# Operands that TensorE turned in a decoder layer are laid out turned in the host-side wrapper

## The diff under test

x also arrives as `x_cols` (each batch turned), the context turned and doubled, the mask turned, doubled and as bytes, Wq, Wk and their biases with columns in the order of the stacks, and every other weight that is used turned arrives turned. The units `xT`, `xwT`, `maskT`, `ctxT`, `wT`, `wdT` go, with their banks and ScalarE copies, and so do VectorE's column copies. DMA now writes `xT` and `ctxT` for each batch. In their place stand three casts of the rounded weights on GpSimd at the `tern` units and three byte casts of the mask on VectorE. The load of Wk and both biases are issued from ScalarE's queue. ORDER loses the letters of the units that went and is otherwise kept, but for the x letters of the loads (placed a little earlier or later) and the `maskin` unit, which takes the place of a load letter near the start.

```diff
     def crossing():
-        return [Unit("xwT", 0, n, "act") for n in range(4)] + [Unit("maskT", 0, 0, "act")]
+        return [Unit("maskin", 0, 0)]
 
     def weights():
-        units = [Unit("abs", 0, n) for n in range(3)] + [Unit("wsum", 0, 0, "dve")]
-        for n in range(2):
-            units += [Unit("tern", 0, n)] + [Unit("wT", 0, (n, d, f), "act") for d in range(CC) for f in range(FH)]
-        units += [Unit("tern", 0, 2)] + [Unit("wdT", 0, (o, f), "act") for o in range(CC) for f in range(FH)]
-        return units
+        return [Unit("abs", 0, n) for n in range(3)] + [Unit("wsum", 0, 0, "dve")] + [Unit("tern", 0, n) for n in range(3)]
...
         if b:
-            chains["r"] += [Unit("xT", b, (0, h), "act") for h in range(QC)]
             chains["r"] += projected(b, 0) + projected(b, 1) + [Unit("v", b, t, "dve") for t in range(0, TB, 2)]
...
+            def load_columns(b, h):
+                sp.dma_start(xT[:, h], xT_v[b, :, :, h * BANK:(h + 1) * BANK]).then_inc(x_loaded[h], 16)
+
+            load_columns(0, 0)
+            sp.dma_start(wq[:], Wq.rearrange("(c p) n -> p c n", p=P)).then_inc(kq_loaded[0], 16)
+            load_columns(0, 1)
...
                 if u.kind == "x_half":
 
-                    if half(u.b, u.idx) > QC:
-                        before = (u.b, 0) if u.idx else (u.b - 1, 1)
-                        sp.wait_ge(unit_ready, find["xT", before[0], (0, before[1])].ready)
-                    sp.dma_start(x_next[:], x_v[u.b, :, u.idx * TH:(u.idx + 1) * TH, :]).then_inc(x_loaded, 16)
+                    last_piece = max(n for n in range(NP) if pieces[n][2] == u.idx)
+                    sp.wait_ge(unit_ready, find["kq", u.b - 1, last_piece].ready)
+                    sp.wait_ge(unit_ready, find["v", u.b - 1, u.idx * TH + 2].ready)
+                    load_columns(u.b, u.idx)
...
+                if u.kind == "tern":
+                    n = u.idx
+                    pool.wait_ge(tern_ready, n + 1)
+                    pool.tensor_scalar((gateT, upT, downT)[n][:].rearrange("p c n -> p (c n)"), raw[n], -ROUND, 1.0, ALU.add, ALU.mult
+                                       ).then_inc(tern_cast, 1)
...
-                if kind == "xT":
-                    h = u.idx[1]
-                    if b == 0:
-                        if h == 0:
-                            stir(u, 13)
-                        pe.wait_ge(first_loaded[h], 16)
-                        mm = turn(u, [y[:, t, d * P:(d + 1) * P] for d in range(CC) for t in tiles(h)])
-                    else:
-                        pe.wait_ge(x_loaded, 16 * ((b - 1) * QC + h + 1))
-                        mm = turn(u, [x_next[:, i, d * P:(d + 1) * P] for d in range(CC) for i in range(TH)])
-                elif kind == "kq":
+                if kind == "kq":
                     t, e, h = pieces[u.idx]
                     if b == 0 and u.idx == 0:
-                        stir(u, 12)
+                        stir(u, 15)
                     if b == 0 and u.idx < 2:
-                        pe.wait_ge(columns_ready, u.idx + 1)
-                    pe.wait_ge(act_taken, find["xT", b, (0, h)].taken)
+                        pe.wait_ge(kq_loaded[1 - t], 16)
+                    pe.wait_ge(x_loaded[h], 16 * (b + 1))
...
-                elif kind == "wT":
-                    n, d, f = u.idx
-                    pe.wait_ge(tern_ready, n + 1)
-                    src = raw[n].rearrange("p (f d) -> p f d", f=FC)
-                    mm = turn_whole(u, [src[:, f * TH + i, d * P:(d + 1) * P] for i in range(TH)])
...
-            load_bias(act, bk_c, bk, bias_loaded[1])
+            act.dma_start(wk[:], Wk.rearrange("(c p) n -> p c n", p=P)).then_inc(kq_loaded[1], 16)
+            act.dma_start(bk_c[:], bk).then_inc(bias_loaded[1], 16)
+            act.dma_start(bq_c[:], bq).then_inc(bias_loaded[0], 16)
...
-            for dst, src, loaded in ((wk, xw[1], kq_loaded[1]), (wq, xw[0], kq_loaded[0])):
-                dve.wait_ge(loaded, 16)
-                for g in range(GE):
-                    for j in range(2):
-                        ins = dve.tensor_copy(
-                            dst[:].rearrange("p c (e g j d h) -> p (c e) g j d h", e=CC, g=GE, j=2, d=D)[:, :, g, j],
-                            src[:].rearrange("p c (e g h j d) -> p (c e) g j d h", e=CC, g=GE, j=2, d=D)[:, :, g, j])
-                ins.then_inc(columns_ready, 1)
...
-                if u.kind == "xwT" and u.idx == 0:
+                if u.kind == "maskin":
                     dve.wait_ge(mask_loaded, 16)
-                    dve.tensor_copy(mask_h, mask_raw).then_inc(mask_ready, 1)
+                    for dst, rows in ((maskT[four[0], :], four[0]), (q_mask[four[0], 1, :], four[0]), (q_mask[four[1], 0, :], four[1])):
+                        ins = dve.tensor_copy(dst, mask_raw[rows, :])
+                    ins.then_inc(mask_ready, 1)
```

More of the change, by code:

```diff
@@ L80 @@
+    "tvt"
 )
@@ L92, in bank, with decoder_layer @@
         return self.banks[0]
-def decoder_layer(nc, x, ctx, mask, Wq, bq, Wk, bk, Wv, bv, Wo, bo, Xq, Xk, Xv, Xo, Wgate, Wup, Wdown, out):
+def decoder_layer(nc, x, x_cols, ctx_cols, mask_cols, Wq, bq, Wk, bk, Wv, bv, Wo, bo, Xq, Xk, Xv, Xo, Wgate, Wup, Wdown, out):
     NB, T, C = x.shape
-    TK = ctx.shape[1]
+    TK = mask_cols.shape[0] // 2
     H = 16
     D = C // H
-    F = Wgate.shape[0]
+    F = Wgate.shape[1]
     TB, CC, FC = T // P, C // P, F // P
@@ L173, in crossing @@
     def crossing():
-        return [Unit("xwT", 0, n, "act") for n in range(4)] + [Unit("maskT", 0, 0, "act")]
+        return [Unit("maskin", 0, 0)]
     def weights():
-        units = [Unit("abs", 0, n) for n in range(3)] + [Unit("wsum", 0, 0, "dve")]
-        for n in range(2):
-            units += [Unit("tern", 0, n)] + [Unit("wT", 0, (n, d, f), "act") for d in range(CC) for f in range(FH)]
-        units += [Unit("tern", 0, 2)] + [Unit("wdT", 0, (o, f), "act") for o in range(CC) for f in range(FH)]
-        return units
+        return [Unit("abs", 0, n) for n in range(3)] + [Unit("wsum", 0, 0, "dve")] + [Unit("tern", 0, n) for n in range(3)]
     def context(b):
-        return ([Unit("ctxT", b, 0, "act")] + [Unit("k2", b, e, "dve") for e in range(CC)]
-                + [Unit("v2", b, 0, "dve")])
+        return [Unit("k2", b, e, "dve") for e in range(CC)] + [Unit("v2", b, 0, "dve")]
     def tiles(c):
@@ L247, in decoder_layer @@
     moves = [(g, h) for e in range(CC) for h in range(QC) for g in range(e * GE, (e + 1) * GE)]
-    first = [Unit("xT", 0, (0, 0), "act")] + [Unit("kq", 0, 0, "act")]
-    for n in range(1, NP):
+    first = []
+    for n in range(NP):
         first += [Unit("kq", 0, n, "act")]
-        first += [Unit("xT", 0, (0, 1), "act")] if n == 1 else []
         first += [Unit("v", 0, t, "dve") for t in tiles(n - SLOTS + 1)[::2]] if n in (SLOTS - 1, SLOTS) else []
@@ L432, in decoder_layer @@
         raw = [view(0, 4), view(4, 4), xt[:].rearrange("p t c -> p (t c)")]
[L433 to L436, removed]
+        mask_raw = view(8, 1, U8)[:, 0:T]
         scrap = turned[:].rearrange("p d q -> p (d q)").bitcast(BF16)
@@ L455, in sem @@
             return st.enter_context(nc.semaphore(name))
-        first_loaded, kq_loaded = [sem(f"first_loaded{h}") for h in range(QC)], [sem("q_loaded"), sem("k_loaded")]
+        x_loaded, kq_loaded = [sem(f"x_loaded{h}") for h in range(QC)], [sem("q_loaded"), sem("k_loaded")]
         bias_loaded = [sem("q_bias_loaded"), sem("k_bias_loaded")]
-        v_loaded, xw_loaded = sem("v_loaded"), [sem(f"xw_loaded{n}") for n in range(2)]
+        v_loaded, xw_loaded = sem("v_loaded"), [sem(f"xw_loaded{n}") for n in range(4)]
         wo_loaded, mask_loaded = sem("wo_loaded"), sem("mask_loaded")
@@ L527, in wait_normed @@
             engine.wait_ge(normed_late if is_late(b, r) else normed, find["apply", b, (r, i)].ready)
-        def load_bias(engine, dst, src, loaded):
-            for g in range(NG):
-                rows = slice(g % GE * P // GE, (g % GE + 1) * P // GE)
-                engine.dma_start(dst[rows, g // GE:g // GE + 1],
-                                 src[g * HG * D:(g + 1) * HG * D].rearrange("(h j d) -> j d h", j=2, d=D),
-                                 allow_slow_non_contiguous=True).then_inc(loaded, 16)
         def pieces_of(g, h):
@@ L566, in load_shift @@
                     sp.dma_start(row[:, i], shiftT[i * 32:i * 32 + HG * TH, m % 2, :]).then_inc(shift_loaded[m % 2], 16)
-            sp.dma_start(y[:, 0:TH, :], x_v[0, :, 0:TH, :]).then_inc(first_loaded[0], 16)
-            sp.dma_start(xw[1][:], Wk.rearrange("(c p) n -> p c n", p=P)).then_inc(kq_loaded[1], 16)
-            sp.dma_start(xw[0][:], Wq.rearrange("(c p) n -> p c n", p=P)).then_inc(kq_loaded[0], 16)
-            sp.dma_start(y[:, TH:TB, :], x_v[0, :, TH:TB, :]).then_inc(first_loaded[1], 16)
-            load_bias(sp, bq_c, bq, bias_loaded[0])
+            def load_columns(b, h):
[3 more added lines that the diff above has]
```

(91 more changed lines are left out.)

115 lines of the change are left out of this document (55 added, 60 removed).

## The computation

```python
def attn(x, Wq, bq, Wk, bk, Wv, bv, Wo, bo):
    q, k, v = (split_heads(x @ W + b) for W, b in ((Wq, bq), (Wk, bk), (Wv, bv)))
    att = jnp.einsum('bhqd,bhkd->bhqk', q, k) / jnp.sqrt(hd)
    att = jax.nn.softmax(jnp.where(tril, att, -jnp.inf), axis=-1)
    return merge(jnp.einsum('bhqk,bhkd->bhqd', att, v)) @ Wo + bo

def xattn(query, key, value, mask, w_q, w_k, w_v, w_o):
    Q, K, V = (split(jnp.einsum('bsd,ed->bse', a, w)) for a, w in ((query, w_q), (key, w_k), (value, w_v)))
    scores = jnp.where(mask, -1e9, jnp.einsum('bhqd,bhkd->bhqk', Q, K) / jnp.sqrt(D_K))
    return jnp.einsum('bsd,ed->bse', merge(jax.nn.softmax(scores, axis=-1) @ V), w_o)

def weight_quant(w):
    scale = 1.0 / jnp.clip(jnp.mean(jnp.abs(w)), 1e-05)
    return jnp.clip(jnp.round(w * scale), -1.0, 1.0) / scale

def bitlinear(x, w):
    return jnp.einsum('bsi,oi->bso', act_quant(x), weight_quant(w))

def ffn(x, w_gate, w_up, w_down):
    return bitlinear(jax.nn.silu(bitlinear(x, w_gate)) * bitlinear(x, w_up), w_down)

x = layernorm(x + attn(x, ...))
x = layernorm(x + xattn(x, ctx, ctx, mask, ...))
x = layernorm(x + ffn(x, ...))
```

## Baseline

| | before |
|---|---|
| time, median of 3 runs | 892.35 us (891.23 to 892.63) |
| span of the profiled execution, core 0 | 890.5 us |
| TensorE matmul busy | 831.7 us, 93% |
| VectorE busy | 676.6 us, 76% |
| ScalarE busy | 603.3 us, 68% |
| GpSimd busy | 381.8 us, 43% |
| chain that ended last | PE 81%, DVE 8%, ACT 6%, issue 3% |

### Its profile

How to read it: one execution, slowest core, us unless ns; L and a number is a source line. 1 busy time by engine, 2 the same in 40 slices (tenths; PEclk the granted TensorE clock), 3 DMA queues, 4 the chain that set the end, 5 groups by cost and what they waited for, 6 DMA issues and landing times.

```text
span 890.5 us, 22275 instructions
## 1 busy us (share of the span) xinstructions
PE 831.7 (93%) x8451; PEld 395.1 (44%) x8451; DVE 676.6 (76%) x1185; ACT 603.3 (68%) x790; POOL 381.8 (43%) x618
## 2 busy tenths in 40 slices
PE   7989999899999999999999999999999999998875
PEld 4633345344554434534454343543535443445533
DVE  5988798558877699877897679774798857836588
ACT  3477876357875588565776569756596559964485
POOL 5632264554343355533443644552523413353244
PEclk9999999999999999999999999999999999999999
DMA  6643124210320211130221012120120100010001
GB/s 166 178 143 89 38 58 123 71 38 13 97 73 5 57 37 35 45 84 1 73 61 49 24 28 59 43 66 18 45 67 1 49 2 2 2 49 1 2 1 49
DMA packets 51176, 45.46 MB, mean 51 GB/s; under 512 B 11138, under 2 KB 49794, under 8 KB 51074
## 3 DMA queue, kind: packets, MB, share of 16 engines
q1 hardware_dynamic: 47298, 39.31, 16.2%
q0 software_dynamic: 1536, 3.15, 1.5%
q10 hardware_dynamic: 2240, 1.58, 0.7%
HBM read 14.49 MB, written 4.19 MB: 21 GB/s over the span
## 4 chain that ended last, share of the span: by engine, by line
PE 81%; DVE 8%; ACT 6%; issue 3%; POOL 1%; ACTq 1%; POOLq 0%; DVEq 0%
PE ps L1051 16%; PE ps L1036 14%; PE ps L824 10%; PE ps L1010 8%; PE ps L849 6%; PE ps L984 5%; PE ps L916 3%; DVE shift L1385 3%; ACT probs L1173 3%; PE ps L994 3%; PE ps L813 2%; PE ps L945 2%; PE ps L799 2%; PE ps L940 2%; PE ps L957 2%
## 5 line engine op out<-in xcount | busy, mean ns | idle before, releaser
L1173 ACT ACTIVATE probs<-ps 128x1024 f32<-128x1024 f32 (+3 forms) x384 | 297.5, 810 | 127.9 <-PE ps L1036 125.0
L1385 DVE TENSOR_REDUCE shift<-ps 128x2 f32<-128x1024 f32 (+2 forms) x224 | 250.0, 1145 | 52.9 <-PE ps L1010 27.1
L1036 PE MATMUL ps<-q_stack,k_stack 64*128 64x512 bf16 (+3 forms) x1536 | 179.3, 326 | 9.8 <-ACT probs L1173 4.1
L708 POOL TENSOR_SCALAR_AFFINE_SELECT probs<-probs 128x512 f32<-128x512 f32 x128 | 81.1, 638 | 213.3 <-ACT probs L1173 212.7
L1051 PE MATMUL ps<-probs,v_aug 128*32 128x512 f32 (+3 forms) x1536 | 159.3, 499 | 0.4 <-POOL probs L708 0.3
L1010 PE MATMUL ps<-k_stack,q_stack 64*128 64x512 bf16 (+3 forms) x768 | 119.0, 327 | 10.5 <-ACT probs L1173 4.7
L1385 DVE TENSOR_REDUCE shift_h<-ps 128x4 bf16<-128x512 f32 (+2 forms) x96 | 98.1, 1046 | 20.1 <-PE ps L1017 19.6
L1036 PEld LDWEIGHTS ps<-q_stack,k_stack 64*128 64x128 bf16 x1536 | 54.1, 94 | 113.2 <-issue 36.7
L1010 PEld LDWEIGHTS ps<-k_stack,q_stack 64*128 64x128 bf16 x768 | 39.4, 93 | 109.1 <-ACT probs L1173 37.8
L1298 DVE TENSOR_REDUCE shift<-ps 128x8 bf16<-128x512 f32 x64 | 40.6, 685 | 26.7 <-PE ps L926 26.5
L1051 PEld LDWEIGHTS ps<-probs,v_aug 128*32 128x32 f32 x1536 | 33.6, 108 | 48.7 <-issue 37.3
(11 more groups left out here) (209 smaller groups left out, 1441.7 us busy)
## 6 DMA issues: line engine op xcount, KB each, us to landing
q_stack<-part_sb SPq DMA_DIRECT2D x168, 64.0 KB, 2.1
k_stack<-part_sb SPq DMA_DIRECT2D x144, 64.0 KB, 2.0
xt<-in_x SPq DMA_DIRECT2D x8, 512.0 KB, 3.9
out_x<-xt SPq DMA_DIRECT2D x7, 512.0 KB, 3.0
k_stack<-part_sb POOLq DMA_DIRECT2D x48, 64.0 KB, 2.3
x_next<-in_x SPq DMA_DIRECT2D x6, 512.0 KB, 4.3
q_stack<-shiftT SPq DMA_DIRECT2D x128, 1.0 KB
q_stack<-part_sb ACTq DMA_DIRECT2D x24, 64.0 KB, 2.8
```

What stands on the lines that cost most here:

```text
L708: pool.affine_select(out=blk, in_=blk, compare_op=ALU.is_ge, fill=0.0, base=0, pattern=[[0, HG], [1, P]], channel_multiplier=-1).then_inc( ...
L1036: mm = pe.matmul(ps[:, u.banks[i], 0:BANK - off], k_stack[rows, part, h, kb * P:(kb + 1) * P], q_stack[rows, part, c, h, off:BANK], start= ...
L1173: act.activation(probs_of(b, n)[:, 2 * p:2 * p + 2, :], pair(u)[:, :, 0:BANK - off], ACT.Exp).then_inc(probs_ready, 1)
L1385: dve.tensor_reduce(to[:, :, pairs[0]:pairs[-1] + 1, qb % TH], pair(u)[:, :, 0:len(pairs) * w].rearrange("p j (h w) -> p j h w", w=w), AX. ...
```

## Timing with the edit

Change in run time: -0.27%.

The kernel after takes 890.02 us (median of 11 runs, 888.84 to 890.65) against 892.35 us before: ratio 0.9973, 95% interval 0.9964 to 0.9983. The forecast was 880.5 us, range 873 to 887; a fifth of the forecast gain came.

A forecast was written before the change was run, and what follows sets the result against it. The prediction took TensorE to bound nearly the whole kernel; start 6.5 plus later TensorE work 8.8, less 2 for mask casts and 1.5 for GpSimd's casts, gave 11.8 us: 892.35 to 880.5 us, range 873 to 887.

The forecast's parts named there:

- The bound: Nearly the whole kernel: TensorE sets the pace, with 81% of the chain of waits and busy 93% of the span.
- Later TensorE work: Behind the start: removed units of x, feed-forward weights and context total 10.4 us, counted at 85%: 8.8 us saved.
- The start: Kernel start: first projection at about 5.3 instead of 9.85 us, plus 2 us for cold projection and second turn: 6.5 us saved.
- Casts of the mask: VectorE between 20 and 60 us: one byte cast of 0.42 us becomes three of about 0.8 us, 2 us lost.
- GpSimd's casts of the rounded weights: GpSimd: three casts of 2048 columns, some 2.1 us each, hold up causal masking: 1.5 us lost.
- The order kept from before: Slower case: kept order meets banks not yet free, batch 1's x loads come late, savings vanish: 894 us; slower 0.03.

## Looking back

### Why the prediction missed by 9.5 us

The main cause: most of the TensorE time that the change removes was not the only thing in the way. VectorE's row maxima run right behind TensorE in the whole of batch 0 and take over the pace as soon as TensorE gets shorter, so that of 10.4 us of TensorE work that the change removes behind the start some 3.4 us arrived and not 8.8. In batch 0 alone it was 1.5 us of 7.5. The second cause is the clock: the kernel after gets a lower one, which took 4.1 us in the profiled execution. In the profiled pair the 9.5 us are 5.4 of later TensorE work, 4.1 of the clock, 1.1 of the start and 0.4 of the mask's casts, less the 1.5 us forecast for GpSimd's casts, which cost nothing.

For VectorE as the pace three measurements speak. Halving the row maxima of batch 0 in the kernel after, with no work taken from TensorE, gave 881.48 us, 7.3 to 8.5 us less (the kernel after had 888.75 and 890.02 us in two measurements) at a granted clock near that of the kernel after; in the traces it ends 6.6 us ahead of one execution of the kernel after and 5.5 us ahead of another. Between 62 and 165 us TensorE's busy time fell by 6.1 us, and the work moved up by 1.5 us, while VectorE's share of the chain of waits there rose from 8.1% to 25.1%. And with each weight unit of the kernel before cut to one transpose, TensorE was busy for 2.1 us less in that stretch and the work moved up by 1.0 us; at an equal granted clock (0.994) the whole kernel was 0.9 us faster.

For the clock: with nearly all the removable transposes left out of the kernel before and nothing added, the time was the same (ratio 0.9992, 0.9977 to 1.0007), because the granted clock fell to 0.987 to 0.994 in ten executions, from 0.992 to 0.996. At 0.994 it took 889.0 us against 892.7 us before.

Step by step:

- **The bound.** The prediction took TensorE, with 81% of the chain and 93% of the span, as the bound of nearly the whole kernel. That average hid batch 0, where VectorE was busy for 89% of the time from 20 to 60 us and for 83% of that from 62 to 165 us. The prediction saw the first and not the second. The missed row was there: VectorE busy 85.5 us of 103.
- **Later TensorE work, counted at 85%, 8.8 us of 10.4.** This is the step that failed. Between 62 and 165 us stood the twelve weight units and two of the six x units, 7.5 us by the prediction's prices. Their loss took 6.1 us off TensorE's busy time, although one projection there ran at the lower clock (3.5 us for 1.9 us), so the size was about right; but 1.5 us arrived, or some 2.0 us with what the fall of the clock at 61 us hides (the kernel with the transposes cut and the one with the mask by DMA, whose traces have no fall there, gain 0.4 and 0.5 us where the first x unit stood). The other four x units and three of the context, priced at 2.9 us, brought 1.9 us; why a third of that did not come no run tests. Together 3.4 us, at most 3.9, a third and not 85%. The weight units stood on the chain with 5.9 us, and that was only the upper limit of their worth: what counts is how far behind the next chain is.
- **The start, 6.5 us.** The traces before and after show 5.4 us of lead by 36 us: the first projection starts at 6.25 instead of 9.85 us, later than the 5.3 us expected since it waits for the load of Wk, and the second turn of x with its wait is gone. The first projection was as slow as before, 3.77 us against 3.54 us. In a second execution of the same program it took 1.98 us, and the lead at the same place was 7.0 us. So the term was about right, and its size depends on the execution.
- **Casts of the mask, 2 us back.** Near: 0.68 and 1.72 us on VectorE, and the lead fell from 5.4 to 3.0 us across them. With the mask written by DMA and no casts the kernel took 885.61 us, 3.1 to 4.4 us less, more than the casts take. That the rest is the clock (0.991 to 0.993 against 0.988 to 0.993) is argued and not shown.
- **GpSimd's casts of the rounded weights, 1.5 us back.** Wrong: they take 1.9 us each, near the 2.1 us expected, but no instruction is seen waiting for them and the lead falls at none of them.
- **The clock, not in the sum.** This term was missing. In the profiled execution of the kernel after, TensorE was at a lower granted clock (0.79 to 0.81 over 8 to 9 us) near 37, 61 and 802 us, each time after idle times behind other engines (1.33 and 0.61 us ahead of the first); the lead lost 1.4, 1.1 and 1.6 us there. The kernel before had 1.00 in the same stretches. In the 16 timed executions of the kernel after the granted clock was 0.988 to 0.993, in 30 of the kernel before 0.992 to 0.996; from how the time follows the clock within each kernel this is worth 2 to 4 us, an estimate. Leaving transposes out of the kernel before was enough to lower it. Of this, "TensorE: Matmul & The Clock Gate" of the Trainium skill, section "Part 1: The HAM clock gate (the "warmup" mystery)", says that the clock follows the engine's recent activity and that where it changes varies from run to run with the phase at the kernel's start. The runs agree with both: the lower clock came with less work on TensorE, and two executions of the kernel after had it at 37, 61 and 802 us, and at 57, 132 and 835 us, with first projections of 3.77 and 1.98 us. Which idle stretch brings a fall is open: filling four of them with 29 idle transposes left the time where it was, 889.0 against 888.75 us, and the added work itself cost 0.4 and 0.9 us in the trace.

The sum as it came, in the traces before and after: 5.4 of the start, -2.4 of the casts, -1.4 and -1.1 of the clock, 1.5 and 1.9 of TensorE's later work, -1.6 of the clock: 2.3 us, beside 2.4 us between the spans. The -1.1 is net of the x unit at 64 us. The order kept from before did no visible harm, and no load of x came late.

### What to carry to other kernels

Price removed work of the busiest engine stage by stage, and ask each time how busy the second engine is there: here, at 83% of a stretch, it took over after the first microsecond or two. A group's share of the chain of waits is the most that its removal can bring, not what it will bring. When work is moved off the busiest engine, keep it off the second one too: here 2.4 us of casts on VectorE took back 2.4 of the first 5.4 us, and a DMA did the same work with no such loss. And compare the granted clock of the timed executions before the times: a kernel with 3.7 us less in its way showed no gain at all, since its clock had fallen by 0.004.

### What the runs showed of the hardware that was not expected

The same program met the lower clock at different places in two executions, and its first four projection matmuls took 3.77 us in one and 1.98 us in the other; a trace is one draw of that, worth over 1 us at the start alone. TensorE with fewer transposes to do was granted a lower clock: 0.987 to 0.994 in ten executions, where the same kernel with all of them had 0.992 to 0.996 in thirty; 0.001 of it went with some 0.8 us of an 892 us kernel. A unit that turns one 128x128 float32 tile keeps TensorE busy for 0.33 us, one that turns four for 0.66 us, so cutting three quarters of the transposes took off half of the time only. A byte cast on VectorE of 64x1024 took 0.68 to 0.90 us, where one of 128x512 took 0.42 us.
